# Filler products between TensorE's first steps, and rq ahead of h2b on GpSimd, in an eight-core encoder layer

## Chip, cores and metric

The kernel runs on the 8 cores of one Trainium2 chip, without traffic between the cores. The metric is the device time of one execution in microseconds, that of the slowest core.

## What is computed

The input x is 64 x 250 x 256 in float32. Four consecutive frames are averaged to one token (63 tokens for each of the 64 batch rows), a position code and a linear layer make h, one attention block with 16 heads of 16 channels (only the 6 largest scores of each row are kept) and one feed-forward layer with rounded activations and ternary weights follow:

```python
out = x.reshape(B, Mb, 4, D).sum(axis=2) / counts
h = concatenate([out, fourier_features(pos)]) @ W.T + b            # token layer
n = layernorm(h); q, k, v = split(n @ w_qkv + b_qkv)
p = softmax(keep_top_6(q @ k.T * hd ** -0.5))
h = h + (p @ v) @ w_out + b_out                                    # residual 1
x_int = clip(round(layernorm(h) / scale), -127, 127)
h = h + (x_int * scale) @ (ternary - 1).T + bias                   # residual 2
```

## The kernel before

Each core takes 8 batch rows as T = 4 tiles. A tile is two batch rows of 64 token places, so 128 partitions (tokens) by 256 channels. Every engine runs its own list of steps, written out by hand in `ORDERS` (line 46): "pool" for GpSimd, "act" for ScalarE, "dve" for VectorE, "pe" for TensorE. A word such as `tok:01@7` is step tok of tile 0, part 1, with PSUM bank 7; `<` names what must have been read before the bank is written again. An engine works through its list in order, and each step begins with waits on semaphores, so a step that waits holds up all behind it on its engine.

TensorE's list begins with two steps warm:0 and warm:1 (`keep_busy`, line 536). They are 16 products of a constant bf16 operand, 128 x 128 by 128 x 512, whose results nobody reads. Then come pos:0 to pos:3 (`positions`, line 568, the position code of each tile, 33 rows deep, in float32), tok:0 and tok:01 (`token_products`, line 573, the two halves of the token layer of tile 0, which wait for the frames summed into xsT), rows:0 between them (`spread_rows`, line 580, one row deep), tok:1 and tok:11 for tile 1, then hnT:0 (`transpose_hn`, line 596, the transposes of the normalised tile 0) and qk:0 (`queries_keys`, line 603).

Between tok:01 and hnT:0 lies the first normalisation of tile 0: VectorE takes statistics from PSUM (st1, line 433, mv1, line 438, ve1, line 443), GpSimd raises the variance to the power -0.5 (rstd1, line 309), VectorE normalises (hn, line 448). ScalarE copies the transposed tile out of PSUM (line 357) before qk:0 can use it. The frames are summed by VectorE (line 417) and by GpSimd (lines 300 and 303).

At the end of a tile, after proj, VectorE adds the residual (h2, line 488), takes statistics (st2, mv2, ve2, line 502), GpSimd makes the factor rq from ve2 (`quant_scale`, line 320) and the sum h2b of h2 and the last bias (`residual_2`, line 324). VectorE scales with rq (qf, line 507), rounds (xi, line 512), TensorE transposes (xiT, line 684), VectorE copies (line 517), TensorE multiplies (ff, line 691), and VectorE adds h2b to make y (line 523), which SyncE sends out. VectorE's list ends with: ve2:2 mv2:3 y:1 ve2:3 qf:2 xi:2 qf:3 xi:3 xiT:2 xiT:3 y:2 y:3.

All loads are issued by SyncE at the start, in the order in which they are wanted.

Of the kernel before, what the change touches and what calls it, by code (L numbers as in the profile page):

```python
# [12 lines left out]
P = 128  # L13
# [21 lines left out]
def order(text):  # L35

    steps = []
    for word in text.split():
        step, _, before = word.partition("<")
        step, _, bank = step.partition("@")  # L40
        name, _, rest = step.partition(":")
        steps.append((name, int(rest[0]), int(rest[1:] or 0), int(bank or 0), before.split(",") if before else []))
    return steps
# [2 lines left out]
ORDERS = {  # L46
    "pool": """
        frames:01 frames:11 rstd1:0 rstd1:1 frames:21 frames:31 rstd1:2 hb:0 rstd1:3 keep:0 hb:1 hb:3 hb:2
        keep:01 keep:1 keep:2 keep:11 keep:21 keep:3 keep:31 h2b:0 rq:0 h2b:1 rq:1 h2b:2 h2b:3 rq:2 rq:3
    """,  # L50
    "act": """
        hx:0 hnT:0 hx:1 k:0 hnT:1 q:0 q:01 k:01 k:11 q:11 k:1 q:1 hx:2 crow:0 hnT:2 exp:0 v:0 q:2 k:2 hx:3 q:21
# [8 lines left out]
        ve2:2 mv2:3 y:1 ve2:3 qf:2 xi:2 qf:3 xi:3 xiT:2 xiT:3 y:2 y:3  # L61
    """,
    "pe": """
        warm:0@0 warm:1@0 pos:0@7 pos:1@6 pos:2@5 pos:3@4 tok:0@7 rows:0@3 tok:01@7 tok:1@6 tok:11@6 hnT:0@2
        qk:0@7<pos:0 hnT:1@2<hnT:0 tok:2@5 qk:01@6<pos:1 tok:21@5 qk:11@7<qk:0 tok:3@4 s:0@0 qk:1@2<hnT:1
        s:01@6<qk:01,qk:11 tok:31@4 crow:0@3 hnT:2@2<qk:1 v:0@5<pos:2 qk:2@3<rows:0 qk:21@2<hnT:2 s:1@0<s:0
        pT:0@7<s:01 hnT:3@6<s:01 v:2@5<v:0 s:2@2<qk:21,qk:2 qk:3@4<pos:3 pT:01@7<pT:0 s:11@0<s:1 v:3@6<hnT:3
        qk:31@5<v:2 s:21@2<s:2 pT:2@4<qk:3 pv:0@7<pT:01 s:3@0<s:11 pT:1@6<v:3 v:1@5<qk:31 pT:11@4<pT:2 pv:01@7
# [9 lines left out]
def turn(engine, name, t, i=0):  # L78

    return [s[1:3] for s in order(ORDERS[engine]) if s[0] == name].index((t, i)) + 1  # L80


def audio_tower(nc, x, w_tok, w_pos, rows, w_qk, w_v, consts, w_out, w_ffn, out):
# [13 lines left out]
    with ExitStack() as ctx:  # L97
        def sb(name, shape, dt=F32):
            return ctx.enter_context(nc.sbuf_tensor(name, shape, dt))
# [10 lines left out]
        pos = sb("pos", [POS + 1, P + D])  # L110
# [11 lines left out]
        one = nc.const_aps.tensor(1.0, [P, 512], BF16)  # L122
# [18 lines left out]
        hnT = sb("hnT", [P, T, CH, P])  # L141
# [11 lines left out]
        h2b = sb("h2b", [P, T, D])  # L153
        st2 = sb("st2", [P, T, 6])
        mv2 = sb("mv2", [P, T, 2])
        rq = sb("rq", [P, T])
# [9 lines left out]
        def in_psum(name, t, i=0):  # L166
            return ps[:, banks[name, t, i], :]
# [93 lines left out]
        @block.sync  # L261
        def _(sp):
            def load_chunk(t, c):
                sp.dma_start(X[:, t, c, :], x[t, :, c, :]).then_inc(x_in[c][t], 16)  # L264

            def load(t):
                for c in range(CH):
                    load_chunk(t, c)

            load_chunk(0, 0)  # L270
            sp.dma_start(pos[:, :], w_pos).then_inc(pos_in, 16)
            sp.dma_start(wtok[:, :, :], w_tok).then_inc(tok_w_in, 16)
            load_chunk(0, 1)
            sp.dma_start(cst[:, :], consts).then_inc(consts_in, 16)
            sp.dma_start(row[:, :, :], rows).then_inc(rows_in, 16)
            load(1)
            sp.dma_start(wqk[:, :, :], w_qk).then_inc(qk_w_in, 16)
            load(2)
            sp.dma_start(wv[:, :, :], w_v).then_inc(v_w_in, 16)
            load(3)  # L280
            sp.dma_start(wo[:, :, :], w_out).then_inc(out_w_in, 16)
            sp.dma_start(tern_i[:, :, :], w_ffn).then_inc(ffn_w_in, 16)
            for _, t, _, _, _ in [s for s in order(ORDERS["dve"]) if s[0] == "y"]:
                sp.wait_ge(y_done, turn("dve", "y", t))
                sp.dma_start(out[t], y[:, t, :]).then_inc(y_out, 16)
            sp.wait_ge(y_out, 16 * T)

        @block.gpsimd
        def _(pool):
# [40 lines left out]
            for name, t, i, _, _ in order(ORDERS["pool"]):  # L330
                steps[name](t, i)

        @block.scalar
        def _(act):
# [67 lines left out]
            for name, t, i, _, _ in order(ORDERS["act"]):  # L402
                steps[name](t, i)
# [131 lines left out]
        def _(pe):  # L535
            def keep_busy(t, i):
                for _ in range(WARM_UP[t]):
                    nc.tensor.matmul(in_psum("warm", t), one[:, 0:P], one, start=True, stop=True)  # L538

            def wait_read(step):  # L540

                name, t, i = order(step)[0][:3]
                if name == "pos":
                    pe.wait_ge(hx_done, turn("act", "hx", t))
                elif name == "rows":
                    pe.wait_ge(bias_rows_done, 1)
                elif name == "hnT":
                    pe.wait_ge(hnT_done, turn("act", "hnT", t))
                elif name == "qk":
                    pe.wait_ge(q_done, turn("act", "q", t, i))  # L550
                    pe.wait_ge(k_done, turn("act", "k", t, i))
                elif name == "v":
                    pe.wait_ge(v_done, turn("act", "v", t))
                elif name == "s":
                    pe.wait_ge(z_done, turn("dve", "z", t, i))
                    pe.wait_ge(mask_done, turn("dve", "mask", t, i))
                elif name == "pT":
                    pe.wait_ge(pT_done, turn("act", "pT", t, i))
                elif name == "pv":
                    pe.wait_ge(oT_done, turn("dve", "oT", t))  # L560
                elif name == "proj":
                    pe.wait_ge(h2_done, turn("dve", "h2", t))
                elif name == "xiT":
                    pe.wait_ge(xiT_done, turn("dve", "xiT", t))
                elif name == "ff":
                    pe.wait_ge(y_done, turn("dve", "y", t))
# [120 lines left out]
            def feed_forward(t, i):  # L687
                pe.wait_ge(ternT_done, 1)
                pe.wait_ge(xiT_done, turn("dve", "xiT", t))
                for c in range(CH):  # L690
# [1 line left out]
                                            start=(c == 0), stop=(c == CH - 1))  # L692
                last.then_inc(ff_ps, 1)

            steps = {"warm": keep_busy, "pos": positions, "tok": token_products, "rows": spread_rows,
                     "crow": project_v_bias, "hnT": transpose_hn, "qk": queries_keys, "v": values, "s": scores,
                     "pT": transpose_p, "pv": weigh_v, "dn": sum_p, "proj": project, "xiT": transpose_xi,
                     "ff": feed_forward}
            for name, t, i, _, before in order(ORDERS["pe"]):
                for other in before:  # L700
                    wait_read(other)
                steps[name](t, i)
# [82 lines left out]
```

## Time and profile before

| | |
|---|---|
| runs shown | 61.53 us median of 3 (61.43 to 62.06) |
| the profiled execution | 61.54 us |
| span of its slowest core (core 1) | 59.8 us |
| spans of the cores | 58.6 to 59.8 us |
| mean granted TensorE clock | 0.943 on core 0, 0.904 on core 1, 0.956 to 0.962 on cores 2 to 7 |
| TensorE products, busy on core 1 | 51.6 us (86%), 534 products |
| VectorE busy on core 1 | 38.7 us (65%) |
| GpSimd busy on core 1 | 27.5 us (46%) |

The span goes from the first to the last instruction of a core; the metric also counts what lies around it. PE is TensorE's products, PEld its weight loads, DVE is VectorE, ACT ScalarE, POOL GpSimd, SP SyncE. The granted clock (PEclk) is a share of TensorE's full speed of 2.4 GHz; 0.50 is 1.2 GHz. A float32 product appears as two records.

### The profile page before, as it was taken

The page shows a single profiled execution, that of the slowest core. Times are in us where ns is not written, and L with a number is a line of the kernel's source. Part 1 is how long each engine was busy: PE and PEld are TensorE (multiplying, and loading weights), DVE is VectorE, ACT ScalarE, POOL GpSimd, SP SyncE. Part 2 cuts the span into 40 slices and gives each one's busy share as a digit, 9 for nine tenths or more (in the row PEclk, how much of TensorE's full clock was granted, in tenths as well). Part 3 has the DMA queues.
Part 4 walks back from the last instruction along what each step waited for, and adds up shares of the span by engine and source line. Part 5 has one row for each costly group of instructions (what it writes and reads, how often), then busy time and mean ns, then how long its engine had stood idle before and what let it go on. Part 6 is the DMA issues. An engine that isn't in the chain of part 4 may idle for free.

```text
span 59.8 us, 1520 instructions; the slowest of 8 cores (58.6 to 59.8 us)
## 1 busy us (share of the span) xinstructions
PE 51.6 (86%) x534; PEld 35.9 (60%) x534; DVE 38.7 (65%) x146; ACT 28.4 (48%) x70; POOL 27.5 (46%) x40
## 2 busy tenths in 40 slices
PE   4999998796999999999999999999999979523800
PEld 1333842336989688797787877877787838202200
DVE  2013005368502299998999999969855798998630
ACT  4300040022466735989989896796856190000000
POOL 5900053906930300499947807177177540772000
PEclk9999999655569999999999999999999999999555
DMA  0369899999600000000000000000000000102022
GB/s 0 110 124 274 178 360 330 317 226 322 249 4 0 0 0 11 0 5 0 11 0 0 0 5 0 11 0 0 0 11 0 0 0 0 57 31 88 5 92 89
DMA packets 2646, 4.35 MB, mean 73 GB/s; under 512 B 428, under 2 KB 973, under 8 KB 2638
## 3 DMA queue, kind: packets, MB, share of 16 engines
q1 hardware_dynamic: 2638, 4.25, 24.4%
q8 instruction: 4, 0.07, 0.5%
q14 instruction: 4, 0.03, 0.2%
HBM read 3.73 MB, written 0.52 MB: 71 GB/s over the span
## 4 chain that ended last, share of the span: by engine, by line
PE 61%; DMA 11%; DVE 9%; SPq 5%; issue 4%; POOL 3%; POOLq 1%; ACT 1%; DVEq 0%
PE ps L609 16%; DMA X<-in_x 11%; PE ps L634 8%; PE ps L645 7%; PE ps L620 7%; PE ps L576 6%; PE ps L677 5%; PE ps L656 5%; PE ps L600 2%; SPq L264 2%; PE ps L668 2%; DVE y L523 2%; DVE h L488 1%; PE ps L592 1%; DVE xiT L517 1%
## 5 line engine op out<-in xcount | busy, mean ns | idle before, releaser
L256 POOL TENSOR_TENSOR pr<-e,pr 128x504 f32<-128x504 f32 x8 | 10.1, 1262 | 6.4 <-ACT e L385 3.8
L609 PE MATMUL ps<-hnT,wqk 128*128 128x128 f32 x64 | 9.9, 307 | 0.6 <-ACT hnT L357 0.6
L456 DVE MAX8 top<-ps 128x8 f32<-128x63 f32 x64 | 9.1, 212 | 1.8 <-PE ps L634 1.8
L609 PEld LDWEIGHTS ps<-hnT,wqk 128*128 128x128 f32 x64 | 9.0, 216 | 1.9 <-ACT hx L352 0.9
L417 DVE TENSOR_REDUCE xsT<-X 128x128 f32<-128x512 f32 x4 | 2.7, 684 | 7.6 <-DMA X<-in_x 7.6
L369 ACT ACTIVATE k<-ps,bk_par,cst 128x128 f32<-128x128 f32 x16 | 6.5, 460 | 2.3 <-PE ps L609 2.3
L576 PE MATMUL ps<-wtok,xsT 128*128 128x256 f32 x16 | 6.4, 486 | 0.6 <-POOL xsT L303 0.4
L538 PE MATMUL ps<-const-bfloat16-1.0 128*128 128x512 bf16 x16 | 5.2, 496 | 0.8 <-PEq L776 0.8
L300 POOL TENSOR_TENSOR X<-X 128x256 f32<-128x256 f32 x4 | 2.9, 724 | 6.0 <-DMA X<-in_x 5.9
L464 DVE TENSOR_TENSOR e<-ps,top 128x504 f32<-128x504 f32 x8 | 5.4, 674 | 0.1
L389 ACT ACTIVATE prT<-ps 128x512 f32<-128x512 f32 x8 | 4.8, 601 | 1.4 <-PE ps L645 1.3
L471 DVE TENSOR_TENSOR pr<-ps,top 128x504 f32<-128x504 f32 x8 | 5.3, 671 | 0.1
L634 PE MATMUL ps<-k,q 32*64 32x128 f32 x128 | 5.3, 280 | 0.0
L385 ACT ACTIVATE e<-e 128x504 f32<-128x504 f32 x8 | 5.0, 630 | 0.5 <-DVE e L464 0.5
L645 PE MATMUL ps<-ident,pr 128*128 128x128 f32 x32 | 5.1, 282 | 0.0
L315 POOL TENSOR_TENSOR hb<-hx,bias_rows 128x256 f32<-128x256 f32 x4 | 2.9, 728 | 4.2 <-ACT bias_rows L346 4.2
L656 PE MATMUL ps<-prT,v 128*32 128x64 f32 x128 | 4.7, 221 | 0.0
L677 PE MATMUL ps<-wo,oT 128*128 128x256 f32 x16 | 4.3, 391 | 0.4 <-DVE oT L481 0.4
L656 PEld LDWEIGHTS ps<-prT,v 128*32 128x32 f32 x128 | 3.8, 110 | 1.3 <-issue 0.7
L576 PEld LDWEIGHTS ps<-wtok,xsT 128*128 128x128 f32 x16 | 2.9, 223 | 2.8 <-issue 2.8
L326 POOL TENSOR_TENSOR h2b<-h,bias_rows 128x256 f32<-128x256 f32 x4 | 3.0, 754 | 3.1 <-DVE h L488 3.1
L309 POOL TENSOR_TENSOR rstd<-var_eps,expo 128x1 f32<-128x1 f32 x4 | 2.2, 551 | 4.8 <-DVE var_eps L443 4.8
(61 smaller groups left out, 80.3 us busy)
## 6 DMA issues: line engine op xcount, KB each, us to landing
X<-in_x SPq DMA_DIRECT2D x8, 256.0 KB, 6.8
wqk<-in_w_qk SPq DMA_DIRECT2D x1, 512.0 KB, 7.1
out<-y SPq DMA_DIRECT2D x4, 128.0 KB, 1.9
wtok<-in_w_tok SPq DMA_DIRECT2D x1, 256.0 KB, 5.5
wv<-in_w_v SPq DMA_DIRECT2D x1, 256.0 KB, 7.7
wo<-in_w_out SPq DMA_DIRECT2D x1, 256.0 KB, 8.4
tern_i<-in_w_ffn SPq DMA_DIRECT2D x1, 256.0 KB, 8.3
pos<-in_w_pos SPq DMA_DIRECT2D x1, 49.5 KB
```

Source lines behind the costliest of these rows:

```text
L256: eng.tensor_tensor(keys(pr, t, i), keys(e, t, i), keys(pr, t, i), ALU.mult).then_inc(p_done[i][t], 1)
L369: last = nc.scalar.activation(k[:, t, c, :, par, :], chunks_in_psum("qk", t, c)[:, 1, :].rearrange("p (b n) -> p b n", b=2), ACT.Identity, ...
L456: last = nc.vector.max(out=top8[:, t, i, r * (HPP // RPP) + g, :], in_=keys_in_psum(t, i)[:, r, g, :])
L464: nc.vector.tensor_tensor(keys(e, t, i).rearrange("p (r g) n -> p r g n", r=RPP), keys_in_psum(t, i), by_key(top8[:, t, i, :, 0:1], t, i), ...
L471: nc.vector.tensor_tensor(keys(pr, t, i).rearrange("p (r g) n -> p r g n", r=RPP), keys_in_psum(t, i), by_key(top8[:, t, i, :, TOP - 1:TOP ...
L538: nc.tensor.matmul(in_psum("warm", t), one[:, 0:P], one, start=True, stop=True)
L576: last = nc.tensor.matmul(in_psum("pos", t)[:, 0:D], xsT[:, t, c, :], wtok[:, c, :], start=False, stop=(c == CH - 1))
L609: last = nc.tensor.matmul(chunks_in_psum("qk", t, c)[:, o, :], wqk[:, ci, at:at + P], hnT[:, t, ci, :], start=(ci == 0), stop=(ci == CH - 1))
L634: last = nc.tensor.matmul(scores_in_psum(t, i)[64 * b:64 * b + 64, j, c * P:(c + 1) * P], q[at, t, c, 64 * b:64 * b + 64], k[at, t, c, b, ...
L645: last = nc.tensor.transpose(in_psum("pT", t, i)[:, at:at + P], pair.rearrange("p a n -> p (a n)"), ident[:, :])
L656: last = nc.tensor.matmul(in_psum("pv", t, i)[32 * r:32 * r + 32, c * P + 64 * b:c * P + 64 * b + 64], v[:, t, b, ROWS * c + r, :, :].rear ...
L677: last = nc.tensor.matmul(in_psum("proj", t)[:, 0:D], oT[:, t, c, :], wo[:, c, :], start=(c == 0), stop=(c == CH - 1))
```

## The change

In TensorE's list new steps `fill:n` are put in. Each issues n products of the form of the warm-up, into the PSUM bank of warm:0, with no wait of its own. They stand after pos:0, pos:1, pos:2 and tok:0 (two each), between tok:1 and tok:11 (two), ahead of hnT:0 (one) and ahead of qk:0 (two). In GpSimd's list rq comes ahead of h2b for every tile, tile by tile; before, it was h2b:0 rq:0 h2b:1 rq:1 h2b:2 h2b:3 rq:2 rq:3.

```diff
     "pool": """
...
-        keep:01 keep:1 keep:2 keep:11 keep:21 keep:3 keep:31 h2b:0 rq:0 h2b:1 rq:1 h2b:2 h2b:3 rq:2 rq:3
+        keep:01 keep:1 keep:2 keep:11 keep:21 keep:3 keep:31 rq:0 h2b:0 rq:1 h2b:1 rq:2 h2b:2 rq:3 h2b:3
...
     "pe": """
-        warm:0@0 warm:1@0 pos:0@7 pos:1@6 pos:2@5 pos:3@4 tok:0@7 rows:0@3 tok:01@7 tok:1@6 tok:11@6 hnT:0@2
-        qk:0@7<pos:0 hnT:1@2<hnT:0 tok:2@5 qk:01@6<pos:1 tok:21@5 qk:11@7<qk:0 tok:3@4 s:0@0 qk:1@2<hnT:1
+        warm:0@0 warm:1@0 pos:0@7 fill:2@0 pos:1@6 fill:2@0 pos:2@5 fill:2@0 pos:3@4 tok:0@7 fill:2@0 rows:0@3 tok:01@7
+        tok:1@6 fill:2@0 tok:11@6 fill:1@0 hnT:0@2 fill:2@0 qk:0@7<pos:0 hnT:1@2<hnT:0 tok:2@5 qk:01@6<pos:1 tok:21@5 qk:11@7<qk:0 tok:3@4 s:0@0 qk:1@2<hnT:1
...
+            def fill(n, i):
+
+                for _ in range(n):
+                    nc.tensor.matmul(in_psum("warm", 0), one[:, 0:P], one, start=True, stop=True)
+
...
-            steps = {"warm": keep_busy, "pos": positions, "tok": token_products, "rows": spread_rows,
+            steps = {"warm": keep_busy, "fill": fill, "pos": positions, "tok": token_products, "rows": spread_rows,
```

## Rows read from the trace of the kernel before

**Rows 1.** Spans and clocks: core, us from first to last instruction, mean clock.
```profile
core 0: 59.6 us, clock 0.943
core 1: 59.8 us, clock 0.904
...
core 6: 59.0 us, clock 0.962
core 7: 59.1 us, clock 0.958
```

**Rows 2.** Stretches of core 1: us, busy PE, PEld, DVE, ACT, POOL, PEclk, DMA, GB/s.
```profile
8.00:10.00 2.00, 2.00 (x6) 0.74 (x6) 0.41 (x1) 0.85 (x4) 1.18 (x2) 1.00 1.08 345
10.00:11.00 1.00, 0.81 (x4) 0.30 (x2) 0.89 (x3) 0.00 (x0) 0.70 (x1) 0.90 1.06 318
...
17.00:18.00 1.00, 1.00 (x7) 0.91 (x7) 0.00 (x0) 0.45 (x2) 0.09 (x1) 0.68 0.00 0
```

**Rows 3.** The same view, one stretch of core 6.
```profile
12.00:13.00 1.00, 0.44 (x3) 0.04 (x1) 0.39 (x3) 0.00 (x0) 0.32 (x1) 1.00 0.87 262
```

**Rows 4.** Chains of core 1, then core 0, at hnT:0: start us, us, what.
```profile
12.89 0.57 PE ps L600 x2
...
13.11 0.42 PE ps L600 x2
```

**Rows 5.** Chain that ended last, core 6: start us, us, what.
```profile
0.82 6.52 PE ps L538 x16
7.35 1.92 PE ps L571 x8
9.27 0.63 PE ps L576 x2
...
10.95 0.64 PE ps L576 x2
...
13.96 0.43 PE ps L600 x2
...
16.46 0.43 PE ps L576 x2
...
45.04 0.88 PE ps L677 x4
```

**Rows 6.** Timeline of TensorE, core 6: start, us, line, operation [idle before, releaser].
```profile
13.96 0.41 PE L600 MATMUL ps<-ident,hn 128*128 128x128 f32 x2 [1.52 <-DVE hn L448]
14.94 1.13 PE L609 MATMUL ps<-hnT,wqk 128*128 128x128 f32 x8 [0.57 <-ACT hnT L357]
```

**Rows 7.** Timeline of GpSimd, core 6, second half of tile 0's frames.
```profile
8.55 0.46 POOL L303 TENSOR_TENSOR xsT<-X 128x128 f32<-128x128 f32 x1
```

**Rows 8.** Timeline of GpSimd, core 6, tail: h2b:1, h2b:3, rq:2, rq:3.
```profile
46.52 0.83 POOL L326 TENSOR_TENSOR h2b<-h,bias_rows 128x256 f32<-128x256 f32 x1 [0.67 <-DVE h L488]
...
51.30 0.72 POOL L326 TENSOR_TENSOR h2b<-h,bias_rows 128x256 f32<-128x256 f32 x1 [0.36 <-DVE h L488]
52.14 0.55 POOL L322 TENSOR_TENSOR rq<-var_eps,expo 128x1 f32<-128x1 f32 x1
52.87 0.67 POOL L322 TENSOR_TENSOR rq<-var_eps,expo 128x1 f32<-128x1 f32 x1 [0.18 <-DVE var_eps L502]
```

**Rows 9.** Chain of core 6, tail: qf:3 and xi:3.
```profile
53.58 0.42 DVE qf L507
...
54.02 0.30 DVE xi L512
```

**Rows 10.** Timeline of weight loads in the warm-up: core 1, then two of core 6.
```profile
4.09 1.41 PEld L538 LDWEIGHTS ps<-const-bfloat16-1.0 128*128 128x128 bf16 x7 [0.17 <-issue]
...
6.33 0.15 PEld L538 LDWEIGHTS ps<-const-bfloat16-1.0 128*128 128x128 bf16 x1 [0.28 <-issue]
6.75 0.10 PEld L538 LDWEIGHTS ps<-const-bfloat16-1.0 128*128 128x128 bf16 x1 [0.28 <-issue]
```

**Rows 11.** Timeline of VectorE, core 6: xi:0, begun while h2b:1 runs.
```profile
47.02 0.49 DVE L512 TENSOR_SCALAR xi<-qf 128x256 f32<-128x256 f32 x1
```

## The prediction

> **What bounds the kernel now.** I read the spans of the cores first [rows 1]. The time is that of the slowest core: core 1 at 59.8 us, in an execution of 61.54 us, so 61.54 - 59.8 = 1.74 us lie around the span. That execution stands 0.01 us from the median of the runs (61.53), so sums made against it may be read against the median. Of the other cores the last two, 6 and 7, end at 59.0 and 59.1 us with a mean granted clock of 0.962 and 0.958; cores 0 and 1 have 0.943 and 0.904 and are later than all the rest.
>
> Then the stretches of core 1 [rows 2]. Core 1's TensorE falls from the full level (1.00, 2.4 GHz) to the half level (0.50, 1.2 GHz) within 10 to 11 us and is back within 17 to 18 us; core 6 has 1.00 even where TensorE is busy for only 0.44 us of 1.00 [rows 3]. What the fall costs: core 1's first transpose hnT:0 stands at 12.89 us in its chain and the span ends at 59.8, 46.9 us later [rows 4]; on core 6 it is 13.96 to 59.0, 45.0 us [rows 5]. That is 1.9 us. Core 0 falls later and needs 59.6 - 13.11 = 46.5 us [rows 4], 1.5 us more than core 6. So only two cores of eight have a loss that a steadier clock could give back, and the best it gives back is 59.8 - 59.1 = 0.7 us, for then core 7 is last.
>
> Then the chain that ended last, on a core whose clock does not fall, core 6 [rows 5]. The reader is to see that it starts on TensorE and never leaves it up to tok:01: 16 warm-up products (0.82, 6.52 us), pos (1.92), tok:0 (0.63), rows, tok:01 (at 10.95). No piece of waiting stands between them: each of these begins where the one before it ends, rows filling the time from 9.90 to 10.95. Then comes the normalisation of tile 0 over VectorE and GpSimd, then hnT:0 at 13.96. The next idle time of TensorE is that of hnT:0, 1.52 us, for hn, and then 0.57 us ahead of qk:0, for the copy of hnT [rows 6]; from qk:0 at 14.94 the chain stays on TensorE to the proj:1 that begins at 45.04 [rows 5]. So what delays tok:01 on such a core delays the end by as much. The data are no limit there: xsT for tok:01 was written by 8.55 + 0.46 = 9.01 us [rows 7], TensorE came to it at 10.95.
>
> Last the tail. rq:2 begins at 52.14 and rq:3 at 52.87 on GpSimd [rows 8], and the chain goes from rq:3 through qf:3 and xi:3 [rows 9] to the product xiT:3, its copy, ff:3 and y:3, each waiting for the one before.
>
> **The fillers.** The words of the change say eleven; the diff's order holds thirteen: 2, 2, 2 and 2 ahead of tok:01, 2 and 1 between tok:1 and hnT:0, 2 ahead of qk:0. Each is one product of the warm-up's form. At full clock seven weight loads of that form took 1.41 us, each 0.10 [rows 10], so one product follows another after (1.41 - 0.10) / 6 = 0.218 us. At half clock it is 0.43 between 6.33 and 6.75 [rows 10]; the granted clock reads 1.00 there, so that column does not show the first rise, the loads do (0.15 us at half clock, 0.10 at full). Core 6 is the latest riser: of its warm-up loads only the last, at 6.75, takes 0.10. So it too has the full clock before pos:0.
>
> (a) The eight ahead of tok:01 have no idle time to fall into: 8 x 0.218 = 1.74 us on the path. The Trainium skill, "TensorE: Matmul & The Clock Gate", section "Back-to-back issue gap", gives about 131 ns per product of 512 columns in a stream with weight loads; by that figure, as an estimate, they would cost 8 x 0.131 = 1.05 us, and the total below would be 63.4 in place of 64.1. The trace has just such a stream, with its loads, at 0.218 [rows 10], and the measurement decides.
>
> (b) They also break up blocks that ran without a seam. The first tok product after pos takes 0.63 us, a tok product in a run 0.43 [rows 5]: 0.20 for a switch. The four pos took 1.92 where 8 x 0.218 = 1.74 would do: 0.18 for the switch from warm-up to pos. Three pos (1, 2 and 3) now come straight after a filler: 3 x 0.18 = 0.54. Entering the fillers, three times after pos and once after tok:0, is not shown; it is nothing if the load is hidden, as within the warm-up, and 0.20 if it is like pos to tok. I take 0.10, one exposed load of [rows 10]: 4 x 0.10 = 0.4 (0 to 0.8). tok:0 after pos:3, and rows, keep the switch that they have.
>
> (c) The three between tok:1 and hnT:0: 3 x 0.218 + 0.2 to 0.4 for switches is 0.85 to 1.05 us, inside the 1.52 that TensorE waits for hn: nothing. Without that cover it would be that sum. tok:11 moves by at most 0.8 us more than tok:01; its statistics st1:1 are behind hn:0 on VectorE, so they do not move on their own account. (d) The two ahead of qk:0: 0.44 + 0.10 in 0.57 of idle time: nothing, at most 0.2.
>
> Sum of the fillers on a core with the full clock: 1.74 + 0.54 + 0.4 = 2.7 us; 1.74 if all switches are hidden, 3.1 if none is. On cores 1 and 0 the same 2.7 put hnT:0 at 15.6 and 15.8 at the latest and, with core 6's 45.0 from there, the end at 60.6 and 60.8 if the clock holds, where core 7's goes to 61.8 (each without GpSimd's part): they are no longer last. The late risers are.
>
> **GpSimd's order.** For tiles 0 and 1 nothing moves: GpSimd is idle ahead of rq:0 and rq:1, waiting for ve2, in either order, and h2b is wanted only by y, much later. For tiles 2 and 3 it does. Before, both h2b run while GpSimd waits for ve2:2. Now rq:2, which starts at 52.14 as before, holds them up behind it, and h2b:2 (0.72, or 0.83 beside VectorE, as h2b:1) comes between rq:2 and rq:3. rq:2 ends at 52.69, h2b:2 at 53.41 to 53.52, rq:3 (0.55) at 53.96 to 54.07, and qf:3 begins about 0.04 later, as now: 54.0 to 54.1 in place of 53.58 [rows 8, 9], 0.45 to 0.5 us late. With rq:3 at its own 0.67 it would be 0.6. Behind rq:3 now stands h2b:3, which runs beside xi:3. xi:0, begun beside an h2b, took 0.49 where xi:3 took 0.30 [rows 8, 9, 11], so up to 0.2; xi:3 would meet only the end of h2b:3, so I take 0.1. Late next: xi:3, xiT:3, ff:3, y:3, each by the same. y:3 has its h2b:3 by 54.8, two us before it needs it: no cost. Sum +0.6, bounds 0.4 (nothing beside xi:3) and 0.85.
>
> **Total.** Largest span with a steady clock 59.1 + 2.7 + 0.6 = 62.4; with 1.74 around it, 64.1 us.
>
> **Rivals.** (1) The fillers pay for themselves: they fall into waits for data and hold the clock on cores 0 and 1. For it speaks that the two cores that fell are the two last; against it, that it needs xsT:01 to come 10.95 - 9.01 + 2.7 = 4.6 us later than core 6 had it, while a core with data that late would have its tok:01 beyond 13.6 already before. With all of it hidden the last core ends at 59.1 + 0.6 = 59.7, 61.4 us: no change. From 2.0 us of hiding (of the 2.7) on, the time comes within 1% of before. If the GpSimd order cost nothing too, 60.8: faster by 1.2%. The Trainium skill, "TensorE: Matmul & The Clock Gate", section "Loop structure matters more than you think", speaks for this rival: dense TensorE work stays warm, long waits between products lose the clock. The trace agrees only in part: core 1 fell right after 2.00 us busy of 2.00, and core 6 held with 0.44 of 1.00 in 12 to 13 [rows 2, 3].
>
> (2) The clock falls all the same, on a core that rises late. The fillers do not touch the wait for hn, they shorten its idle part from 1.52 to about 0.5 us, and six cores held through the longer one, as their mean clocks of at least 0.956 show; so I give it little. Price 1.5 to 1.9 us: 64.1 + 1.7 = 65.8. If it falls on core 1 alone, 60.6 + 0.6 + 1.9 + 1.74 = 64.8, inside the forecast.
>
> (3) The switches are all hidden: 59.1 + 1.74 + 0.4 + 1.74 = 63.0, the low end of the forecast. The high end is 59.1 + 3.1 + 0.85 + 1.74 = 64.8.
>
> **The numbers.** Forecast with its low and high end 0.78 (63.0 to 64.8), rival 2 0.11 (65.8), rival 1 0.08 (61.4), its faster form 0.03 (60.8). The range 62.8 to 65.3 takes 0.2 us off the low end, for cores 6 and 7 differ by 0.1 and cores that rise earlier end sooner, and goes half of the way to rival 2 at the other; it leaves out rival 1 (0.11) and about half of rival 2. Within 1% means within about 0.62 us of 61.53, about what a measurement of this kernel can tell from no change: faster 0.03, same 0.08, slower 0.89.
>
> **What would show it.** On a core without a fall: pos spread over about 1.92 + 6 x 0.218 + 0.54 + 0.3 = 4.1 us, tok:01 starting some 2.7 us later than 10.95, the idle time ahead of hnT:0 down to about 0.5 us, the one ahead of qk:0 at next to nothing, hnT:0 to the end 45.0 + 0.6. In the tail, h2b:2 between rq:2 and rq:3 and qf:3 some 1.3 us after rq:2's end instead of 0.9. I am wrong if TensorE shows idle time between the fillers and tok:01 on the last core, if hnT:0 moves by less than 1.7 us, or if rq:3 follows rq:2 as closely as now.

## The result, and the profile after

The changed kernel takes 64.28 us (64.19 to 64.33, 4 runs) where the kernel before takes 61.52; the ratio is 1.0453, 95% interval 1.0414 to 1.0491. It is slower by 2.8 us. The profiled execution took 64.19 us with a span of 62.4 us on its slowest core, so 1.79 us lie around it. Some executions are longer, with a lower granted clock on the cores of one die; the ratios compare executions without those, while a median may include them.

The cores of the changed kernel, us from first to last instruction and mean granted clock:

```profile
core 0: 61.1 us, clock 0.950
core 1: 62.4 us, clock 0.962
...
core 7: 62.2 us, clock 0.959
```

No core has a mean below 0.950; before, core 1 had 0.904 and core 0 0.943 [rows 1]. The granted clock stays at 1.00 on all eight cores in every stretch from 4 to 50 us. The clock was held, and the kernel is slower all the same.

The chain that ended last on core 1 (start us, us, what; line numbers after the fillers stand five higher, L543 is the fillers, L576 pos, L581 tok, L589 rows, L605 hnT):

```profile
0.83 6.41 PE ps L538 x16
7.23 0.63 PE ps L576 x2
7.86 0.54 PE ps L543 x2
8.40 0.63 PE ps L576 x2
...
10.73 0.62 PE ps L576 x2
11.36 0.63 PE ps L581 x2
11.99 0.43 PE ps L543 x2
12.42 1.05 PE ps L589 x2
13.47 0.64 PE ps L581 x2
...
16.48 0.41 PE ps L605 x2
```

TensorE goes from the warm-up to tok:01 without a break, as before [rows 5], but through 6.24 us (7.23 to 13.47) in place of 3.61 (7.34 to 10.95): 2.63 us more. Each pair of fillers between pos takes 0.54 us and each pos after it 0.63; the pair between tok:0 and rows takes 0.43.

The timeline of TensorE on the same core, fillers after tok:01 and the two waits of [rows 6] (idle time before it and its releaser in brackets):

```profile
14.37 0.60 PE L543 MATMUL ps<-const-bfloat16-1.0 128*128 128x512 bf16 x2
14.80 0.59 PE L581 MATMUL ps<-wtok,xsT 128*128 128x256 f32 x2
15.23 0.38 PE L543 MATMUL ps<-const-bfloat16-1.0 128*128 128x512 bf16 x1
16.48 0.41 PE L605 MATMUL ps<-ident,hn 128*128 128x128 f32 x2 [0.87 <-DVE hn L448]
16.73 0.60 PE L543 MATMUL ps<-const-bfloat16-1.0 128*128 128x512 bf16 x2
17.46 1.13 PE L614 MATMUL ps<-hnT,wqk 128*128 128x128 f32 x8
```

The wait for hn shrank from 1.52 to 0.87 us and the one for the copy of hnT is filled; neither step comes later behind tok:01 than before (hnT:0 16.48 - 13.47 = 3.01 us, as 13.96 - 10.95; qk:0 0.98 us behind hnT:0, as before). The wait shrank by 0.65 us, three times 0.218: going from tok to a filler and back, both 128 rows deep, costs nothing here (tok:11, between two fillers, takes 15.23 - 14.80 = 0.43 us). From hnT:0 to the end it is 62.4 - 16.48 = 45.9 us, 0.9 more than the 45.0 of core 6 before; over all cores whose clock holds it is 45.9 to 46.1 where it was 45.0 to 45.3. That part is in the tail. GpSimd and VectorE on core 1 there, timelines:

```profile
54.73 0.55 POOL L322 TENSOR_TENSOR rq<-var_eps,expo 128x1 f32<-128x1 f32 x1 [3.19 <-DVE var_eps L502]
55.24 0.72 POOL L326 TENSOR_TENSOR h2b<-h,bias_rows 128x256 f32<-128x256 f32 x1
55.31 0.80 DVE L507 TENSOR_SCALAR qf<-h,mv,rq 128x256 f32<-128x256 f32 x1
55.92 0.60 POOL L322 TENSOR_TENSOR rq<-var_eps,expo 128x1 f32<-128x1 f32 x1
...
56.49 0.72 POOL L326 TENSOR_TENSOR h2b<-h,bias_rows 128x256 f32<-128x256 f32 x1
56.55 0.81 DVE L507 TENSOR_SCALAR qf<-h,mv,rq 128x256 f32<-128x256 f32 x1
...
57.40 0.29 DVE L512 TENSOR_SCALAR xi<-qf 128x256 f32<-128x256 f32 x1
```

rq:3 begins 1.19 us after rq:2 in place of 0.73 [rows 8], with h2b:2 between them, and qf:3, which begins 0.06 us after h2b:3, takes 0.81 us in place of 0.42 [rows 9].

### The profile page after: what moved, and what is told of

The parts are those of the page before. It is cut to its first block, busy times and chain, and to the rows that moved or that the text cites. A ratio compares the mean times of both kernels' runs of the same rounds, so it can differ in the third digit from the quotient of the medians.

```text
span 62.4 us, 1546 instructions; the slowest of 8 cores (61.1 to 62.4 us)
## 1 busy us (share of the span) xinstructions
PE 53.8 (86%) x547; PEld 35.3 (56%) x547; DVE 39.4 (63%) x146; ACT 28.3 (45%) x70; POOL 27.1 (43%) x40
## 4 chain that ended last, share of the span: by engine, by line
PE 76%; DVE 11%; issue 3%; POOL 3%; ACT 1%; POOLq 1%; DVEq 0%
PE ps L614 13%; PE ps L538 10%; PE ps L639 8%; PE ps L650 7%; PE ps L625 7%; PE ps L661 6%; PE ps L581 5%; PE ps L576 4%; PE ps L543 4%; PE ps L682 3%; PE ps L673 3%; PE ps L605 2%; DVE xiT L517 2%; PE ps L589 2%; DVE y L523 2%
## 5 line engine op out<-in xcount | busy, mean ns | idle before, releaser
L614 PE MATMUL ps<-hnT,wqk 128*128 128x128 f32 x64 | 8.8, 282 | 0.1
L614 PEld LDWEIGHTS ps<-hnT,wqk 128*128 128x128 f32 x64 | 7.8, 191 | 1.4 <-issue 0.7
L538 PE MATMUL ps<-const-bfloat16-1.0 128*128 128x512 bf16 x16 | 6.4, 587 | 0.8 <-PEq L781 0.8
L352 ACT ACTIVATE hx<-ps 128x256 f32<-128x256 f32 x4 | 1.5, 386 | 8.9 <-DVE hn L448 8.9
L433 DVE BATCH_NORM_STATS2 st<-ps 128x6 f32<-128x256 f32 x4 | 1.7, 428 | 6.1 <-PE ps L581 6.1
L581 PE MATMUL ps<-wtok,xsT 128*128 128x256 f32 x16 | 4.9, 399 | 0.0
L322 POOL TENSOR_TENSOR rq<-var_eps,expo 128x1 f32<-128x1 f32 x4 | 2.2, 560 | 5.9 <-DVE var_eps L502 5.9
L538 PEld LDWEIGHTS ps<-const-bfloat16-1.0 128*128 128x128 bf16 x16 | 2.1, 139 | 4.6 <-issue 4.6
```

Source lines behind the costliest of these rows:

```text
L581: last = nc.tensor.matmul(in_psum("pos", t)[:, 0:D], xsT[:, t, c, :], wtok[:, c, :], start=False, stop=(c == CH - 1))
L614: last = nc.tensor.matmul(chunks_in_psum("qk", t, c)[:, o, :], wqk[:, ci, at:at + P], hnT[:, t, ci, :], start=(ci == 0), stop=(ci == CH - 1))
```

## Experiments

Eleven runs. The theory: two separate losses, the eight early fillers on TensorE's path ahead of tok:01 and the tail of GpSimd's order, against a small gain from a held clock. "Falls" below counts the cores of eight whose granted clock goes to 0.50 before 20 us in the profiled execution.

**The parts alone.** First the fillers with GpSimd's old order:

```diff
-        ... rq:0 h2b:0 rq:1 h2b:1 rq:2 h2b:2 rq:3 h2b:3
+        ... h2b:0 rq:0 h2b:1 rq:1 h2b:2 h2b:3 rq:2 rq:3
```

> The thirteen fillers alone, GpSimd's order as before. Theory (two separate costs): the last core's tok:01 comes 2.6 us later than in the kernel before at the same warm-up, the tail is that of before, so 59.1 + 2.6 + 1.7 = 63.4 us. Rival (the tail is late only because of the fillers): about 64.3 us, as with both parts.

Measured: 63.20 us, ratio 1.027 (1.023 to 1.0309), no falls. Then GpSimd's new order without fillers:

```diff
-        ... h2b:0 rq:0 h2b:1 rq:1 h2b:2 h2b:3 rq:2 rq:3
+        ... rq:0 h2b:0 rq:1 h2b:1 rq:2 h2b:2 rq:3 h2b:3
```

> GpSimd's order alone, no fillers. Theory: rq:3 comes 0.4 us later behind h2b:2 and qf:3 takes 0.4 us longer beside h2b:3, so 61.5 + 0.8 = 62.3 us, with first transposes where they were before. By the size that was forecast (0.6 us): 62.1. Rival (the order costs nothing by itself): 61.5 us.

Measured: 62.36 us, ratio 1.0132 (1.0086 to 1.0178), five falls. On core 0, which did not fall, hnT:0 to the end takes 59.6 - 13.69 = 45.9 us, and both qf are slow there too (timeline of VectorE, core 0, GpSimd's order alone):

```profile
52.52 0.80 DVE L507 TENSOR_SCALAR qf<-h,mv,rq 128x256 f32<-128x256 f32 x1
...
53.77 0.81 DVE L507 TENSOR_SCALAR qf<-h,mv,rq 128x256 f32<-128x256 f32 x1
```

With the fillers alone hnT:0 to the end takes 44.9 to 45.3 us on all eight cores, as before. The two losses are separate: 1.7 us (2.5 for the early fillers, as shown next, less what the held clock gives back) and 0.85 us add up to 2.55 of the 2.76.

**What the early fillers cost, and where.** Only the five late ones, between tok:1 and qk:0:

```diff
-        ... pos:0@7 fill:2@0 pos:1@6 fill:2@0 pos:2@5 fill:2@0 pos:3@4 tok:0@7 fill:2@0 rows:0@3 tok:01@7
+        ... pos:0@7 pos:1@6 pos:2@5 pos:3@4 tok:0@7 rows:0@3 tok:01@7
```

> Only the five fillers between tok:1 and qk:0, GpSimd's order as before. Theory: they fall into idle time and cost nothing, hnT:0 stays 3.0 us behind tok:01; if they hold the clock too, no core falls in the first 20 us and the time is 59.1 + 1.7 = 60.8 us. Rival 1 (they hide but hold nothing): cores still fall, 61.5 us. Rival 2 (they don't hide): about 1.0 us more, 62.5 us.

Measured, with GpSimd's old order: 60.72 us, ratio 0.9884 (0.9849 to 0.9919), no falls. It is 1.2% faster than the kernel before, and faster than the change. The late fillers hide, as the timeline of TensorE on core 7 shows:

```profile
12.56 0.38 PE L543 MATMUL ps<-const-bfloat16-1.0 128*128 128x512 bf16 x1
13.81 0.41 PE L605 MATMUL ps<-ident,hn 128*128 128x128 f32 x2 [0.87 <-DVE hn L448]
14.05 0.60 PE L543 MATMUL ps<-const-bfloat16-1.0 128*128 128x512 bf16 x2
```

hnT:0 is at 13.81 with a warm-up that ended at 7.20, 6.61 us later; on core 6 before it was 13.96 - 7.34 = 6.62. Against the fillers alone (63.20) this kernel lacks only the eight early ones: they cost 2.5 us. Once more, to see whether the gain and the clock repeat (the same kernel, and the kernel before beside it for one execution):

> The five late fillers alone, once more. If they hold the clock, at most one or two cores of eight fall (0, 2 and 1 of 8 in the three profiles with them) and the time is 60.7 us, 0.8 less than before; if that was chance, several cores fall and it is 61.5 us.

> The kernel before once more, for the granted clock of its eight cores in the first 20 us. If a fall there belongs to this order of TensorE, some cores of eight fall again (2 of 8 in its profile, 5 of 8 with the same TensorE list and the other GpSimd order); if it was chance, none need fall. Time 61.5 us.

Measured: 60.79 us, ratio 0.9893 (0.9845 to 0.994), no falls; the kernel before 61.43 us, with three falls. Then the eight early ones in one block ahead of pos:0, with the five late ones kept:

```diff
+        warm:0@0 warm:1@0 fill:8@0 pos:0@7 pos:1@6 pos:2@5 pos:3@4 tok:0@7 rows:0@3 tok:01@7
```

> GpSimd's order as before; the eight fillers that stood between pos, tok and rows stand in one block ahead of pos:0, the five later ones stay. Theory (0.218 us for each product, the rest for the switches between fillers and pos): from the end of the warm-up to tok:01 3.6 + 1.74 = 5.35 us where the change has 6.24, and 0.9 us less in time than with the fillers spread, about 62.5 us. Rival (no cost for a switch, each filler simply takes 0.33 us): the same time as with the fillers spread, 63.4 us.

Measured: 62.93 us, ratio 1.0238 (1.0186 to 1.0289), 0.27 us below the spread ones, where 0.9 was expected. On core 2, the one that did not fall, the term is as expected: chain that ended last,

```profile
7.27 1.75 PE ps L543 x8
9.02 1.92 PE ps L576 x8
10.95 0.63 PE ps L581 x2
...
12.62 0.64 PE ps L581 x2
```

Eight fillers take 1.75 us, 0.218 each, pos is back at 1.92, and tok:01 comes 12.62 - 7.27 = 5.35 us after the warm-up. The switches are real. What takes the gain back is the clock: seven of eight cores fall. Core 2 comes out of the warm-up last of the eight and still ends first, at 60.4 us against 60.6 to 61.0; with 1.7 around that it would be 62.1 us, an estimate of the time without the falls. Stretches of core 3 (us; busy PE, PEld, DVE, ACT, POOL; granted clock; DMA, GB/s):

```profile
11.00:12.00 1.00, 1.00 (x4) 0.29 (x2) 0.00 (x0) 0.00 (x0) 0.25 (x1) 1.00 1.14 231
12.00:13.00 1.00, 1.00 (x4) 0.62 (x4) 0.00 (x0) 0.00 (x0) 0.00 (x0) 0.97 0.70 213
13.00:14.00 1.00, 1.00 (x4) 0.42 (x3) 0.77 (x3) 0.00 (x0) 0.00 (x0) 0.50 1.00 330
```

TensorE was busy without a gap when it fell, on all seven cores. Last, of the early ones only the pair between tok:0 and rows:0, on top of the late ones:

```diff
-        ... pos:3@4 tok:0@7 rows:0@3 tok:01@7
+        ... pos:3@4 tok:0@7 fill:2@0 rows:0@3 tok:01@7
```

> The five late fillers and, of the eight early ones, only the two between tok:0 and rows:0. Theory (these stand between two steps of float32 whose switch is there anyway): 2 x 0.218 = 0.44 us and nothing for a switch, so tok:01 3.6 + 0.44 = 4.05 us after the end of the warm-up and 61.15 us. By the 0.10 us for entering that was forecast: 4.15 us. Rival (a full switch of 0.2 us as at pos): 4.25 us.

Measured: 61.05 us, ratio 0.9953 (0.9921 to 0.9985), no falls. The chain on core 2:

```profile
7.15 1.92 PE ps L576 x8
9.07 0.63 PE ps L581 x2
9.70 0.43 PE ps L543 x2
10.14 1.05 PE ps L589 x2
11.19 0.64 PE ps L581 x2
```

tok:01 comes 4.04 us after the warm-up: 0.43 for the pair, nothing for entering it.

**What the tail costs, and why.** Two more orders of GpSimd, on the kernel with the late fillers alone, each with one of the two suspected losses. First rq:3 on time and both h2b behind it:

```diff
-        ... h2b:0 rq:0 h2b:1 rq:1 h2b:2 h2b:3 rq:2 rq:3
+        ... h2b:0 rq:0 h2b:1 rq:1 rq:2 rq:3 h2b:2 h2b:3
```

> The kernel with only the late fillers, whose GpSimd list ends h2b:0 rq:0 h2b:1 rq:1 rq:2 rq:3 h2b:2 h2b:3: rq:3 follows rq:2 at once, and both h2b stand behind it. Theory (two losses in the tail, rq:3 late behind h2b:2, and qf:3 slow beside an h2b that began before it): rq:3 begins 0.7 us after rq:2 as before, but qf:3 takes 0.8 us beside h2b:2; 0.4 us more than with the late fillers alone, 61.1 us. Rival (only the lateness of rq:3 costs): no loss, 60.7 us.

Measured: ratio 1.0037 (0.9989 to 1.0085), which at 61.5 us is 61.7: 1.0 us above the late fillers alone, more than expected. GpSimd and VectorE on core 6, which did not fall (two did):

```profile
52.59 0.68 POOL L322 TENSOR_TENSOR rq<-var_eps,expo 128x1 f32<-128x1 f32 x1 [0.18 <-DVE var_eps L502]
53.24 1.45 POOL L326 TENSOR_TENSOR h2b<-h,bias_rows 128x256 f32<-128x256 f32 x2
...
53.31 0.81 DVE L507 TENSOR_SCALAR qf<-h,mv,rq 128x256 f32<-128x256 f32 x1
54.15 0.70 DVE L512 TENSOR_SCALAR xi<-qf 128x256 f32<-128x256 f32 x1
```

rq:3 is on time, 0.72 us behind rq:2, and the rival that only its lateness costs falls. Both qf:3 (0.81 for 0.41) and xi:3 (0.70 for 0.29) run beside an h2b: 0.8 us, and 59.6 - 13.70 = 45.9 us from hnT:0 to the end. I had counted qf:3 alone; the second h2b follows the first without a break and meets xi:3. This loss is not that of the change, where xi:3 keeps its 0.29; it shows that qf:3 is slow with rq:3 on time. Then one h2b between the two rq and none behind them:

```diff
-        ... h2b:0 rq:0 h2b:1 rq:1 h2b:2 h2b:3 rq:2 rq:3
+        ... h2b:0 rq:0 h2b:1 rq:1 h2b:2 rq:2 h2b:3 rq:3
```

> The kernel with only the late fillers, whose GpSimd list ends h2b:2 rq:2 h2b:3 rq:3: one h2b between the two rq, none behind them. Theory (two losses): rq:3 begins 1.2 us after rq:2 in place of 0.7, qf:2 is slow beside h2b:3, which rq:3's lateness hides, and qf:3 takes its 0.41 us; 0.4 us more, 61.1 us. Rival (only the speed of qf:3 costs): 60.7 us. By both losses as in the change: 61.6 us.

Measured: ratio 0.9946 (0.9863 to 1.0028), which at 61.5 us is 61.2, 0.4 above the late fillers alone, as expected; but the interval (60.7 to 61.7 us) holds the rival's 60.7 and the 61.6 of both losses too, so the rows decide. One core fell. Core 6, which did not:

```profile
52.16 0.55 POOL L322 TENSOR_TENSOR rq<-var_eps,expo 128x1 f32<-128x1 f32 x1 [1.20 <-DVE var_eps L502]
...
53.36 0.60 POOL L322 TENSOR_TENSOR rq<-var_eps,expo 128x1 f32<-128x1 f32 x1
...
52.75 0.80 DVE L507 TENSOR_SCALAR qf<-h,mv,rq 128x256 f32<-128x256 f32 x1
...
53.99 0.41 DVE L507 TENSOR_SCALAR qf<-h,mv,rq 128x256 f32<-128x256 f32 x1
```

rq:3 is late (1.20 us behind rq:2), qf:2 is slow where the wait for rq:3 hides it, qf:3 is not; from hnT:0 to the end 59.6 - 13.99 = 45.6 us, 0.4 more than the 59.0 - 13.81 = 45.2 with the late fillers alone. So each of the two losses is some 0.4 us by itself, and the change has both.

**A shorter warm-up.** The warm-up stands at the head of the same path. With the late fillers, 12 and 8 products in place of 16:

```diff
-WARM_UP = (8, 8)
+WARM_UP = (8, 4)
```

> The kernel with only the late fillers, with 12 warm-up products in place of 16. Theory (the warm-up sets when tok:01 runs, the data are early): up to four products at half clock less, 4 x 0.43 = 1.7 us, of which the later rise takes some back on pos; about 1.0 us less, 59.7 us. Rival 1 (the data set the start by then): xsT of tile 0 comes between 8.8 and 10.4 us, no more than 0.5 us less, 60.3 us. Rival 2 (the clock rises later or falls with a shorter warm-up): 60.7 us or more.

Measured: ratio 0.9874 (0.9721 to 1.0028), within that interval no different from 16; all eight cores fall. Core 1's stretches:

```profile
6.00:8.00 2.00, 2.00 (x9) 1.50 (x10) 0.00 (x0) 0.00 (x0) 0.00 (x0) 1.00 0.81 214
8.00:10.00 2.00, 2.00 (x5) 0.55 (x5) 0.69 (x1) 0.86 (x4) 1.31 (x3) 0.77 0.99 319
10.00:12.00 2.00, 2.00 (x5) 1.31 (x6) 0.77 (x3) 0.00 (x0) 1.05 (x2) 0.50 1.20 297
```

Its hnT:0 stands at 13.83, where with 16 products it stood between 12.45 and 14.10 in the two profiles of that kernel: what the shorter warm-up gives, the fall takes. On core 1 pos began at 5.87, 1.3 us earlier than on core 7 with 16, and hnT:0 came no earlier. The data begin to matter too: core 6 waits for xsT (0.27 and 1.34 us).

> The kernel with only the late fillers, with 8 warm-up products. Theory (the data set the start by then): tok:01 waits for xsT, pos runs partly at half clock, about the time with 12. Rival (the clock rises much later without them): 61 us or more.

Measured: 62.69 us, ratio 1.021 (1.0085 to 1.0334), the rival's side. The warm-up ends at 4.40 on every core, all of it at half clock by its products (0.43 apart) and loads (0.15). On four cores pos takes 3.8 us by the timeline, where it takes 2.0 at full clock, and hnT:0 comes as late as 15.87; on the other four it takes 2.0 to 2.4, and their clock falls within 8 to 9 us.

## Why the prediction was right, point by point

The forecast was 64.1 us, and 64.28 was measured. That the span of the profiled execution is the very 62.4 forecast is partly luck: the fillers cost 0.07 less than forecast and the tail 0.28 more, and the last core started from less than the 59.1 that was taken (core 6's 59.0, with a warm-up that ended 0.11 earlier: 59.0 - 0.11 + 2.63 + 0.88 = 62.4). The mechanisms are those of the forecast, but for one in the tail.

**The bound.** Right. On a core with the full clock the path is TensorE up to tok:01, and what is put in there comes out at the end: removing the eight early fillers alone gives back 2.5 us, and leaving only them out of the thirteen turns a loss into a gain.

**(a) and (b), eight fillers and their switches.** Forecast 2.7, measured 2.63 us. The products cost 0.218 each, as read from the warm-up [rows 10] and shown again in one block (1.75 for eight). pos after a filler cost 0.63 against 0.43 in a run (0.48 on average before), 0.20 for the switch where 0.18 was taken; pos with its fillers took 11.36 - 7.23 = 4.13 us, forecast 4.1. The one difference is entering: 0.10 after pos, as taken (0.54 for a pair), but nothing after tok:0 (0.43).

**(c) and (d), the five late ones.** Forecast nothing, measured nothing: hnT:0 is 3.01 us behind tok:01 and qk:0 0.98 behind hnT:0 with and without them. The switches of 0.2 to 0.4 in (c) were not there: 0.87 us of the wait is left, where about 0.5 was forecast. The wait covered them either way, so that miss cost nothing.

**GpSimd's order.** Forecast 0.6 (0.4 to 0.85); measured 0.88 by the spans and 0.85 by the run with this part alone, at the upper bound or just above it. rq:3's lateness was well sized: 0.45 to 0.5 forecast; 1.19 - 0.73 = 0.46 measured, of which 0.08 comes back because rq:3 and its hand-over take 0.63 instead of 0.71. The mis-sized term is "xi:3 would meet only the end of h2b:3, so I take 0.1". It was qf:3 that met h2b:3, from its first 0.06 us on, and paid 0.40; xi:3 came after it. The forecast put nothing on qf:3, and gave no reason. Before, qf:0 kept its 0.40 beside h2b:1, but there it had begun first (timeline of VectorE, core 6 before):

```profile
46.36 0.40 DVE L507 TENSOR_SCALAR qf<-h,mv,rq 128x256 f32<-128x256 f32 x1
```

h2b:1 began at 46.52 [rows 8], and it was h2b:1 that took longer, 0.83 for 0.72. The Trainium skill, "SBUF — State Buffer", section "Who interferes with whom", says that issue order, not the kind of operation, decides which of VectorE and GpSimd is held up. The runs here agree: begun first, qf:0 kept its 0.40 and h2b paid; begun second, qf paid 0.39 to 0.40 in every profile with an h2b just ahead of it. By that rule the loss of qf:3 could have been seen. "For tiles 0 and 1 nothing moves" does not hold either: with the new order qf:1 took 0.57 us beside h2b:1. That is far ahead of the tail, and rq:2 came only 0.07 us later behind hnT:0 (54.73 - 16.48 against 52.14 - 13.96). So 0.07 + 0.38 + 0.39 make up 0.84 of the 0.88.

**The rivals.** Rival 1 (the fillers pay for themselves) did not decide, but half of it holds: the clock was held. Taken alone, by the five that hide, it is worth 0.7 to 0.8 us (60.72 and 60.79 against 61.5), just the 59.8 - 59.1 = 0.7 that was worked out as its most. In the change it is in the forecast's base, which starts from 59.1. Rival 2 (a fall on a late core) did not happen: no falls in the two profiles with all thirteen fillers as in the change. Rival 3 (hidden switches) is refuted by pos's 0.63 and by the block; only the switches next to tok cost nothing.

## What to carry to other kernels

A filler is free only where its engine waits: count what is queued behind it on the path before counting what it does for the clock, and remember the seams that it cuts into a run of like products. Here the five fillers that hide gave 1.1 to 1.2%, and the eight that do not took 4%. Before putting a short operation ahead of a long one on GpSimd, look at the next tile's short one, which now stands behind the long one, and at which VectorE operation will begin while the long one runs.

## What the runs showed of the hardware that was not expected

The clock's fall does not go by how busy TensorE looks. With the order of before (three profiles) 10 of 24 cores fell, with the late fillers and 16 warm-up products (four profiles) 3 of 32, with fillers between pos or after tok:0 as well (three profiles) 0 of 24; but with the eight in one block and the late ones kept 7 of 8, and with 12 warm-up products and the late ones 8 of 8. All seven falls with the block, and six of the eight with 12 products, came out of stretches that were busy throughout (the other two cores had waited for data), and what ran there were mostly the float32 steps pos, tok and rows. In the other direction, core 0 before held 1.00 through a whole us without a product (12 to 13) and fell only after 15. No run here varied one property of the products alone, so the cause stays open. The Trainium skill, "TensorE: Matmul & The Clock Gate", section "Loop structure matters more than you think", has dense work keep the clock; the spread fillers (0 of 24) agree, the block (7 of 8) and the short warm-up (8 of 8) do not.

A switch between a filler and a float32 step was paid where the number of rows changed, not where the type did: pos, 33 rows deep, took 0.63 after a filler in place of 0.43, and a pair of fillers after pos 0.10 more; between the fillers and tok, both 128 rows deep, nothing was paid in either direction (0.43 for a pair after tok, 0.43 for tok:11 after a pair).

A qf or xi of VectorE that began while an h2b ran on GpSimd, with more than 0.3 us of it left, ended 0.14 to 0.16 us after that h2b on every core of every profile, whenever it had begun: qf took 0.81 in place of 0.41 when it began 0.06 us after the h2b, 0.57 when it began 0.30 after, and xi took 0.49 in place of 0.29 beside h2b:1 [rows 8, 11]. With 0.2 us of the h2b left (qf:0 in the new order) it kept its 0.41. The middle case, tile 1 of the changed kernel on core 1:

```profile
50.82 0.72 POOL L326 TENSOR_TENSOR h2b<-h,bias_rows 128x256 f32<-128x256 f32 x1
...
51.12 0.57 DVE L507 TENSOR_SCALAR qf<-h,mv,rq 128x256 f32<-128x256 f32 x1
```

It ends at 51.69, 0.15 us after h2b:1 (51.54). So what such an operation pays is set by how much of the other is still to run.
